# Three edits around one engine's waits in an attention kernel: the order of GpSimd's masking, a half-masked buffer weighed by 64 rows, and the place of an output copy

## The chip, the cores and the metric

The kernel runs on one core of one Trainium2 chip. The metric is the device time of one execution in microseconds (us). Before the change the median of 3 runs is 3242.99 us (3241.14 to 3244.86).

## The reference

The input `x` has 2 batches of 2048 tokens with 1024 features. One layer is computed on it, in fp32:

```
x = x + layernorm(attention(layernorm(x)))
x = x + layernorm(ffn(layernorm(x)))

attention: qkv = h @ w_qkv.T + b_qkv      32 query heads in 8 groups, 32 features each
           q, k = rope(q), rope(k)
           scores = q . k / 32, masked; probs = softmax(scores); ctx = probs @ v
           out = ctx @ w_dense.T + b_dense
mask:      blocks of 64 tokens: key block j is seen from query block i if j <= i and
           (i - j < 16 or (j + 1) % 8 == 0), and no key later than its query
ffn:       base = h @ W_base.T + b_base, plus two of 8 low-rank experts, chosen by a router
```

## The kernel before

The program has three stages, one after the other. `project` computes queries, keys and values and stores them in HBM, each as a high and a low part. `attend` computes the attention. `finish` applies the dense layer, both norms and the expert layer. The change touches `attend` alone.

**Units, phases, slots.** `attend` works through 64 units: 16 pairs of batch and key group, and in each of them 4 query blocks of 512 tokens, called u0 to u3 here (`w % UPB`). A unit is a list of phases, and a phase holds one or two slots (`PLAN`, L642). A slot is one or two pieces `(key, start, mid, end)`: key tile `key` (128 keys) against the query columns `start` to `end` of the unit, for the four heads of the group. Columns `start` to `mid` see all keys of the tile except for causality. Columns `mid` to `end` see only the upper 64 keys of the tile (the mask works in blocks of 64). Where `mid == start` the whole piece is half masked.

**One slot's way.** TensorE computes the transposed scores, keys on the partitions (`scores`, L1139), ScalarE their exponentials into `probs[gs % 4]` (`exponents`, L1013), one instruction for each head and piece. GpSimd sets masked entries to zero (`fix`, L922): the diagonal 128 columns at L934, the half-masked columns at L939. TensorE multiplies the buffer with the values, each head into its own 32 rows of `ps_o` (`weigh_v`, L1153, matmul at L1167).

**The sums of the softmax.** Each slot has a role. TAKEN slots (the first two of a unit) are added by GpSimd into `total` (L954), POOLED slots are added to it by GpSimd (L963), and WEIGHED slots are summed by TensorE with a matrix of ones (`sum_slot`, L1182, matmul at L1176). At the second phase of the next unit TensorE weighs `total` with ones too (`sum_total`).

**Who is ahead of whom.** In phase `k` TensorE issues the scores of phase `k + 1`, mixed with the matmuls for the row maxima of later units (L1117, reduced by VectorE at L1072 and L1076), and then the weighing of phase `k`. So a buffer is filled one phase before it is weighed. GpSimd's order in phase `k` is written out by hand (L968 to L978): in the first phase of a unit it masks the slots of phase `k + 1` and then adds; in the others it does all additions of phase `k` and then masks the slots of phase `k + 1`. Only the last phases of u0 (slots of 256 and 128 columns) and of u1 (the same widths) hold two slots.

**What TensorE waits for.** Before weighing a slot it waits for the masking (`fix_done`), for the exponentials (`exp_done`), and at a unit's first slot for `o_done`: ScalarE must have copied the result of the unit before out of `ps_o` (`out_o`, L991 to L996). ScalarE issues that copy behind the second of the four exponentials of the unit's second slot (`h == 1`, L1039).

Of the kernel before, what the change touches and what calls it, by code (L numbers as in the profile page):

```python
# [31 lines left out]
P = 128  # L32
BATCH, SEQ, HID = 2, 2048, 1024
HEADS, GROUPS = 32, 8
HD = HID // HEADS
# [4 lines left out]
TG = 512  # L40
NTG = BATCH * SEQ // TG
TPG = TG // P
UPB = SEQ // TG
# [597 lines left out]
TAKEN, POOLED, WEIGHED = "first of the sum", "added by GpSimd", "summed by TensorE"  # L641
# [23 lines left out]
def attend(nc, masks, ident, q_hi, q_lo, k_hi, k_lo, v_in, o_out, sum_out, w_dense, w_all, wd, wa, context):  # L665
# [9 lines left out]
    prelude, items_in, phase0 = place_maxima(PHASES, CHUNKS)  # L675
    NPH = len(items_in)
    phase0.append(NPH)
    unit_of = [w for w in range(UNITS) for _ in PHASES[w % UPB]]
    slots_in, slots = [], []
# [5 lines left out]
    slot0 = [slots_in[phase0[w]][0] for w in range(UNITS)] + [NSLOTS]  # L685
    chunk0 = [0, *itertools.accumulate(len(CHUNKS[w % UPB]) for w in range(UNITS))]

    def is_fixed(w, piece):
        key, start, mid, end = piece
        return key >= (w % UPB) * TPG or end > mid  # L690

    fix0 = [0, *itertools.accumulate(sum(is_fixed(w, piece) for piece in pieces) for w, _, pieces, _ in slots)]
    adds, added_by = 0, []
    for gs, (w, k, pieces, role) in enumerate(slots):
        if role == TAKEN:
# [10 lines left out]
    with ExitStack() as ctx:  # L706
# [7 lines left out]
        v_sb = [sb(f"v_a{i}", [P, SEQ // P, HD]) for i in range(2)]  # L714
        ones = sb("ones", [P, HD])
# [190 lines left out]
        @block.gpsimd  # L906
        def _(pool):
            pool.memset(ones[:], 1.0).then_inc(ones_set, 1)
            for j in range(2):
                pool.wait_ge(ones_set, j + 1)  # L910
                pool.memset(kp[j][3 * HD:3 * HD + 1, :].bitcast(F32), 1.0).then_inc(ones_set, 1)
            pool.wait_ge(ones_set, 3)

            def split_low(j):

                _, src, high, low, kept = job_parts(j)
                pool.wait_ge(w_high, j + 1)
                if kept and kept_before(j):
                    pool.wait_ge(wa_stored, kept_before(j))
                pool.tensor_tensor(low, src, high.bitcast(F32), ALU.subtract).then_inc(w_low, 1)  # L920

            def fix(gs):  # L922

                w, _, pieces, _ = slots[gs]
                if fix0[gs + 1] > fix0[gs]:
                    pool.wait_ge(exp_done, (gs + 1) * QPG)
                    pool.sem_inc(passed, 1)
                for piece in pieces:
                    key, start, mid, end = piece
                    if not is_fixed(w, piece):  # L930
                        continue
                    if key >= (w % UPB) * TPG:
                        p = probs[gs % 4][:, :, start:start + P]
                        pool.affine_select(out=p, in_=p, compare_op=ALU.is_ge, fill=0.0, base=0,  # L934
                                           pattern=[[0, QPG], [1, P]], channel_multiplier=-1
                                           ).then_inc(fix_done, 1)
                    else:
                        p = probs[gs % 4][:, :, mid:end]
                        pool.affine_select(out=p, in_=p, compare_op=ALU.is_ge, fill=0.0, base=-BLOCK,  # L939
                                           pattern=[[0, QPG], [0, end - mid]], channel_multiplier=1  # L940
                                           ).then_inc(fix_done, 1)

            def add(gs):

                w, _, pieces, role = slots[gs]
                count = added_by[gs - 1] if gs else 0
                into = total[w % 2]
                if role == TAKEN and gs == slot0[w]:
                    start = slots[gs + 1][2][0][1]
                    if w >= 2:  # L950
                        pool.wait_ge(weighed, phase0[w - 1] + 2)
                    pool.wait_ge(exp_done, (gs + 2) * QPG)
                    pool.wait_ge(fix_done, fix0[gs + 2])
                    pool.tensor_tensor(into[:, :, start:TG], probs[gs % 4][:, :, start:TG],  # L954
                                       probs[(gs + 1) % 4][:, :, start:TG], ALU.add).then_inc(added, 1)
                    if start > 0:
                        pool.tensor_copy(into[:, :, 0:start], probs[gs % 4][:, :, 0:start]).then_inc(added, 1)
                elif role == POOLED:
                    pool.wait_ge(exp_done, (gs + 1) * QPG)
                    pool.wait_ge(fix_done, fix0[gs + 1])  # L960
                    for n, (key, start, mid, end) in enumerate(pieces):
                        pool.wait_ge(added, count + n)
                        pool.tensor_tensor(into[:, :, start:end], into[:, :, start:end],  # L963
                                           probs[gs % 4][:, :, start:end], ALU.add).then_inc(added, 1)

            for gs in slots_in[0]:
                fix(gs)
            for k in range(NPH):  # L968
                if k == phase0[unit_of[k]] and k + 1 < NPH:
                    for gs in slots_in[k + 1]:  # L970
                        fix(gs)
                for gs in slots_in[k]:
                    add(gs)
                if k != phase0[unit_of[k]] and k + 1 < NPH:
                    for gs in slots_in[k + 1]:
                        fix(gs)
                if job_at(k) is not None:
                    split_low(job_at(k))  # L978
            context.low(pool, 0, 0)

        @block.scalar
        def _(act):
# [49 lines left out]
            for k, w in enumerate(unit_of):  # L1032
                for what, unit, _ in items_in[k]:
                    if what == "row":
                        row(unit)
                for gs in slots_in[k + 1] if k + 1 < NPH else ():
                    for h in range(QPG):
                        exponents(gs, h)
                        if h == 1 and w > 0 and k == phase0[w]:  # L1039
                            out_o(w - 1)  # L1040
                        if h == 1 and w > 0 and k == phase0[w] + 2:
                            out_sum(w - 1)
                if job_at(k) is not None:
                    split_high(job_at(k))
# [55 lines left out]
        def _(pe):  # L1100
# [52 lines left out]
            def weigh_v(gs):  # L1153


                w, _, pieces, _ = slots[gs]
                if fix0[gs + 1] > fix0[gs]:
                    pe.wait_ge(fix_done, fix0[gs + 1])
                if gs == slot0[w]:
                    if w % UPB == 0:  # L1160
                        pe.wait_ge(v_in_s[w // UPB % 2], (w // UPB // 2 + 1) * 16)
                    if w > 0:
                        pe.wait_ge(o_done, w)
                pe.wait_ge(exp_done, (gs + 1) * QPG)
                for piece, (key, start, mid, end) in enumerate(pieces):
                    for h in range(QPG):
                        mm = pe.matmul(ps_o[h * HD:(h + 1) * HD, start:end], v_sb[w // UPB % 2][:, key, :],  # L1167
                                       probs[gs % 4][:, h, start:end], start=(gs == slot0[w]),
                                       stop=(gs + 1 == slot0[w + 1] and piece == len(pieces) - 1),
                                       skip_group_check=True, tile_position=(0, h * HD))  # L1170
                return mm

            def weigh_ones(source, start, end, first, last):

                for h in range(QPG):
                    mm = pe.matmul(ps_sum[h * HD:(h + 1) * HD, start:end], ones[:], source[:, h, start:end],  # L1176
                                   start=first, stop=last, skip_group_check=True, tile_position=(0, h * HD))
                return mm

            summed = [False] * UNITS  # L1180

            def sum_slot(gs):  # L1182
                w, _, pieces, _ = slots[gs]
                for key, start, mid, end in pieces:
                    if not summed[w] and w > 0:
                        pe.wait_ge(sum_done, w)
                    mm = weigh_ones(probs[gs % 4], start, end, not summed[w], False)
                    assert summed[w] or (start, end) == (0, TG)
                    summed[w] = True
                return mm  # L1190

            def sum_total(w):
                pe.wait_ge(added, added_by[slot0[w + 1] - 1])
                if not summed[w] and w > 0:
                    pe.wait_ge(sum_done, w)
                return weigh_ones(total[w % 2], 0, TG, not summed[w], True)

            def maxima(some):
                for what, w, c in some:
# [472 lines left out]
```

## Time and profile before

| | us |
|---|---|
| median of 3 runs | 3242.99 |
| the profiled execution, its own time | 3242.61 |
| its span in the trace | 3240.9 |
| TensorE (PE) busy | 3104.2 (96%) |
| VectorE (DVE) busy | 2035.0 (63%) |
| GpSimd (POOL) busy | 1733.7 (53%) |
| ScalarE (ACT) busy | 1359.2 (42%) |

The 1.7 us between span and time of the profiled execution lie around the program. The table is a mean over three stages with different loads; the stage of the change runs from about 620 to 2350 us. Matmuls are pipelined and the ends of them are modelled, so a busy TensorE says that it was fed, and an idle one that it waited.

### The profile page before, as it was taken

What the parts mean: (1) busy time and instruction counts of PE and PEld (TensorE: products, weight loads), DVE (VectorE), ACT (ScalarE), POOL (GpSimd) and SP (SyncE); (2) the same over time, 40 slices, a digit from 0 to 9 for tenths busy, and PEclk for the clock granted to TensorE, in tenths of its full rate; (3) what the DMA queues carried; (4) which work ended last, traced back from release to release, by engine and by line L of the source; (5) the groups of instructions that cost most, each with busy time, mean ns of one, the idle gap of its engine ahead of it and who ended that gap; (6) DMA issues with size and microseconds to landing.
All of it is one profiled execution on the core that took longest, in us unless ns stands there. A gap on an engine that the chain in (4) does not pass through costs nothing. (4 is left out here: it accounts for less than half of the span.)

```text
span 3240.9 us, 51499 instructions
## 1 busy us (share of the span) xinstructions
PE 3104.2 (96%) x18656; PEld 2167.5 (67%) x18656; DVE 2035.0 (63%) x4894; ACT 1359.2 (42%) x3047; POOL 1733.7 (53%) x1059
## 2 busy tenths in 40 slices
PE   6999999799999999999999999999879999999997
PEld 5888888555555555555555555555469998888886
DVE  7677775566666666666666666666335555555554
ACT  3222222156666666666666666666611111111121
POOL 2222222268887887878787888788712222222221
PEclk9999999789999999999999999999989999999999
DMA  5333332413213222223112321231262222222221
GB/s 178 119 117 122 131 111 79 131 31 81 64 32 74 74 57 62 57 68 77 47 52 67 81 64 31 72 77 38 59 207 80 78 79 79 78 78 78 79 78 39
DMA packets 213901, 259.90 MB, mean 80 GB/s; under 512 B 48144, under 2 KB 131472, under 8 KB 213648
## 3 DMA queue, kind: packets, MB, share of 16 engines
q1 hardware_dynamic: 213648, 256.61, 27.9%
q8 instruction: 148, 2.42, 0.3%
q14 instruction: 105, 0.86, 0.1%
HBM read 165.78 MB, written 90.24 MB: 79 GB/s over the span
## 5 line engine op out<-in xcount | busy, mean ns | idle before, releaser
L1023 ACT ACTIVATE probs<-ps_s 128x512 f32<-128x512 f32 (+3 forms) x2368 | 974.7, 499 | 531.8 <-PE ps_s L1149 495.7
L963 POOL TENSOR_TENSOR total<-total,probs 128x2048 f32<-128x2048 f32 (+6 forms) x288 | 809.4, 2811 | 29.4 <-POOL total L963 5.9
L1149 PE MATMUL ps_s<-qp,kp 97*128 97x512 f32 (+3 forms) x2368 | 764.1, 371 | 11.0 <-DMA qp<-max_row 4.5
L1149 PEld LDWEIGHTS ps_s<-qp,kp 97*128 97x128 f32 x2368 | 420.5, 190 | 313.6 <-ACT probs L1023 173.1
L1072 DVE CUSTOM_DVE_ANT_0 masked<-ps_d,mask_diag 128x512 bf16<-128x512 f32 (+3 forms) x686 | 432.4, 636 | 209.0 <-PE ps_d L1117 192.0
L1167 PE MATMUL ps_o<-probs,v_a 128*32 128x512 f32 (+6 forms) x4736 | 474.9, 493 | 39.3 <-POOL probs L934 15.5
L1117 PE MATMUL ps_d<-kp,qp 96*128 96x512 f32 (+3 forms) x1196 | 468.8, 399 | 19.8 <-DMA ident_sb<-ident_dram 15.9
L1076 DVE TENSOR_REDUCE part_max<-ps_d 128x1 f32<-128x512 f32 (+1 forms) x510 | 316.9, 621 | 171.1 <-PE ps_d L1117 168.8
L1373 POOL TENSOR_TENSOR rstd<-var_eps,minus_half_f 128x1 f32<-128x1 f32 x96 | 52.9, 551 | 550.1 <-DVE var_eps L1445 550.1
L324 POOL TENSOR_TENSOR swapped<-swapped,cos_sin 128x512 f32<-128x512 f32 x80 | 128.9, 1611 | 352.7 <-DVE swapped L413 352.7
L954 POOL TENSOR_TENSOR total<-probs 128x1536 f32<-128x1536 f32 (+1 forms) x64 | 275.1, 4298 | 67.1 <-ACT probs L1023 61.7
L934 POOL TENSOR_SCALAR_AFFINE_SELECT probs<-probs 128x512 f32<-128x512 f32 x256 | 162.6, 637 | 249.3 <-ACT probs L1023 249.3
L1117 PEld LDWEIGHTS ps_d<-kp,qp 96*128 96x128 f32 x1196 | 228.9, 192 | 99.0 <-DVE part_max L1072 24.6
L1072 DVE CUSTOM_DVE_ANT_0 masked<-ps_m,mask_diag 128x512 bf16<-128x512 f32 (+3 forms) x338 | 214.9, 636 | 95.4 <-PE ps_m L1117 92.6
L474 PE MATMUL ps_qk<-xt_hi,wqk_hi 128*128 128x512 f32 x640 | 257.0, 401 | 2.1 <-DVE xt_lo L388 1.4
L474 PE MATMUL ps_qk<-xt_hi,wqk_lo 128*128 128x512 f32 x640 | 254.9, 398 | 0.0
L474 PE MATMUL ps_qk<-xt_lo,wqk_hi 128*128 128x512 f32 x640 | 254.0, 397 | 0.0
L1117 PE MATMUL ps_m<-kp,qp 96*128 96x512 f32 (+3 forms) x596 | 238.0, 399 | 1.7 <-DVE part_max L1076 1.1
L1167 PEld LDWEIGHTS ps_o<-probs,v_a 128*32 128x32 f32 x4736 | 106.2, 108 | 190.8 <-issue 95.0
L364 ACT ACTIVATE raw<-ps_qk,bqk 128x512 f32<-128x512 f32 x80 | 55.3, 691 | 395.3 <-PE ps_qk L474 388.6
L1076 DVE TENSOR_REDUCE part_max<-ps_m 128x1 f32<-128x512 f32 (+3 forms) x258 | 160.3, 621 | 93.0 <-PE ps_m L1117 91.9
L581 PE MATMUL ps_d<-wd_hi,ctx_hi 128*128 128x512 f32 x512 | 207.9, 406 | 10.7 <-DVE a_sb L1457 6.6
(136 smaller groups left out, 5285.3 us busy)
## 6 DMA issues: line engine op xcount, KB each, us to landing
qp<-q_hi SPq DMA_DIRECT2D x128, 256.0 KB, 3.9
xin<-x_dram SPq DMA_DIRECT2D x32, 512.0 KB, 4.1
q_hi<-hi SPq DMA_DIRECT2D x64, 256.0 KB, 2.0
q_lo<-lo SPq DMA_DIRECT2D x64, 256.0 KB, 2.4
qp<-q_lo SPq DMA_DIRECT2D x64, 256.0 KB, 4.7
o_all<-o_sb SPq DMA_DIRECT2D x64, 256.0 KB, 3.2
ctx_t<-o_all SPq DMA_DIRECT2D x32, 512.0 KB, 6.4
inv<-inv_sums SPq DMA_DIRECT2D x128, 128.0 KB, 6.0
```

The lines of the kernel that those rows point to most:

```text
L324: pool.tensor_tensor(swapped[r % 2][:], swapped[r % 2][:], cos_sin[j][:, 1, :], ALU.mult).then_inc(sin_done, 1)
L474: mm = pe.matmul(ps_qk[(j * QK_TILES + r) % 4][:], w[:, k, r * P:(r + 1) * P], x_t[j][:, k, :], start=(k == 0 and part == 0), stop=(k == K ...
L581: mm = pe.matmul(bank, parts[x_part][:, k, :], weights[w_part][:, k, cols], start=(j == 0), stop=(last and j == 3 * KC - 1))
L934: pool.affine_select(out=p, in_=p, compare_op=ALU.is_ge, fill=0.0, base=0, pattern=[[0, QPG], [1, P]], channel_multiplier=-1).then_inc(fix ...
L954: pool.tensor_tensor(into[:, :, start:TG], probs[gs % 4][:, :, start:TG], probs[(gs + 1) % 4][:, :, start:TG], ALU.add).then_inc(added, 1)
L963: pool.tensor_tensor(into[:, :, start:end], into[:, :, start:end], probs[gs % 4][:, :, start:end], ALU.add).then_inc(added, 1)
L1023: last = act.activation(probs[gs % 4][:, h, start:end], ps_s[tile % 3][:, start:end], ACT.Exp)
L1072: dve.tensor_tensor_reduce(masked[c // n_seg % 2][:, 0:width], bank[:, 0:width], mask_diag[:, 512 - width:512], 1.0, NEG, ALU.add, ALU.max ...
L1076: dve.reduce_max(part_max[:, h * TPG + tl, seg:seg + 1], bank[:, 0:segments[seg][1]], AX.X).then_inc(reduced, 1)
L1117: pe.matmul(bank[:, 0:width], query(h), k[0:3 * HD, start:start + width], start=True, stop=True).then_inc(chunk_done, 1)
L1149: mm = pe.matmul(ps_s[tile % 3][:, start:end], kp[w // UPB % 2][0:3 * HD + 1, key * P:(key + 1) * P], qp[w % 4][0:3 * HD + 1, h, start:end ...
L1167: mm = pe.matmul(ps_o[h * HD:(h + 1) * HD, start:end], v_sb[w // UPB % 2][:, key, :], probs[gs % 4][:, h, start:end], start=(gs == slot0[w ...
```

## The change

1. **GpSimd's order.** Where a phase has two slots to add, the masking of the next phase's slot now stands between the two additions. It stood behind both.
2. **64 rows.** A half-masked piece in a WEIGHED slot is no longer masked. TensorE multiplies only the partitions 64 to 127 of `probs`, values and ones (`keys_of`), in the array's rows from 64 on. `fix` leaves the piece out, and nothing waits for it. In the plan this is one slot of each u3, its eighth: key tile 3 with all 512 columns.
3. **The output copy.** `out_o` follows the first exponential of the slot, not the second.

```
-    def is_fixed(w, piece):
+    def keys_of(piece, role):
         key, start, mid, end = piece
-        return key >= (w % UPB) * TPG or end > mid
+        return slice(P // 2 if mid == start and role == WEIGHED else 0, P)
+    def is_fixed(w, piece, role):
+        key, start, mid, end = piece
+        return key >= (w % UPB) * TPG or end > mid and keys_of(piece, role).start == 0
...
             for k in range(NPH):
-                if k == phase0[unit_of[k]] and k + 1 < NPH:
-                    for gs in slots_in[k + 1]:
-                        fix(gs)
-                for gs in slots_in[k]:
+                upto = slots_in[k][0] if k == phase0[unit_of[k]] else slots_in[k][0] + max(len(slots_in[k]) - 1, 1)
+                for gs in range(slots_in[k][0], upto):
                     add(gs)
-                if k != phase0[unit_of[k]] and k + 1 < NPH:
-                    for gs in slots_in[k + 1]:
-                        fix(gs)
+                for gs in slots_in[k + 1] if k + 1 < NPH else ():
+                    fix(gs)
+                for gs in range(upto, slots_in[k][-1] + 1):
+                    add(gs)
...
-                        if h == 1 and w > 0 and k == phase0[w]:
+                        if h == 0 and w > 0 and k == phase0[w]:
                             out_o(w - 1)
...
+                    keys = keys_of(pieces[piece], role)
                     for h in range(QPG):
-                        mm = pe.matmul(ps_o[h * HD:(h + 1) * HD, start:end], v_sb[w // UPB % 2][:, key, :],
-                                       probs[gs % 4][:, h, start:end], start=(gs == slot0[w]),
+                        mm = pe.matmul(ps_o[h * HD:(h + 1) * HD, start:end], v_sb[w // UPB % 2][keys, key, :],
+                                       probs[gs % 4][keys, h, start:end], start=(gs == slot0[w]),
                                        stop=(gs + 1 == slot0[w + 1] and piece == len(pieces) - 1),
-                                       skip_group_check=True, tile_position=(0, h * HD))
+                                       skip_group_check=True, tile_position=(keys.start, h * HD))
...
-                    mm = pe.matmul(ps_sum[h * HD:(h + 1) * HD, start:end], ones[:], source[:, h, start:end],
-                                   start=first, stop=last, skip_group_check=True, tile_position=(0, h * HD))
+                    mm = pe.matmul(ps_sum[h * HD:(h + 1) * HD, start:end], ones[keys], source[keys, h, start:end],
+                                   start=first, stop=last, skip_group_check=True,
+                                   tile_position=(keys.start, h * HD))
```

GpSimd around the end of a u0, the second one of the program, before. `probs1` and `probs2` are the last two slots of u0, `probs3` and `probs0` the first two of u1; `total0` is u0's sum, `total1` u1's:

```order
L934 AFFINE_SELECT probs1<-probs1 128x4x128
L934 AFFINE_SELECT probs2<-probs2 128x4x128
L963 TENSOR_TENSOR total0<-total0,probs1 128x4x256
L963 TENSOR_TENSOR total0<-total0,probs2 128x4x128
L934 AFFINE_SELECT probs3<-probs3 128x4x128
L954 TENSOR_TENSOR total1<-probs3,probs0 128x2048
L920 TENSOR_TENSOR wa_sb_lo<-staged,wa_sb_hi 128x580
```

And the same place in the changed kernel:

```order
L940 AFFINE_SELECT probs1<-probs1 128x4x128
L940 AFFINE_SELECT probs2<-probs2 128x4x128
L970 TENSOR_TENSOR total0<-total0,probs1 128x4x256
L940 AFFINE_SELECT probs3<-probs3 128x4x128
L970 TENSOR_TENSOR total0<-total0,probs2 128x4x128
L960 TENSOR_TENSOR total1<-probs3,probs0 128x2048
L926 TENSOR_TENSOR wa_sb_lo<-staged,wa_sb_hi 128x580
```

The masking of `probs3`, which u1's first weighing needs, has moved ahead of the 128-column addition. The end of u1 reads alike.

GpSimd in the later phases of a u3, the first one of the program, before. `probs3` is the seventh slot, `probs0` the eighth (key tile 3, half masked), `probs1` the ninth:

```order
L934 AFFINE_SELECT probs3<-probs3 128x4x128
L939 AFFINE_SELECT probs3<-probs3 128x4x64
L963 TENSOR_TENSOR total1<-total1,probs3 128x4x384
L963 TENSOR_TENSOR total1<-total1,probs3 128x4x64
L939 AFFINE_SELECT probs0<-probs0 128x2048
L934 AFFINE_SELECT probs1<-probs1 128x4x128
L939 AFFINE_SELECT probs1<-probs1 128x4x64
L963 TENSOR_TENSOR total1<-total1,probs1 128x4x256
```

And in the changed kernel:

```order
L940 AFFINE_SELECT probs3<-probs3 128x4x128
L945 AFFINE_SELECT probs3<-probs3 128x4x64
L970 TENSOR_TENSOR total1<-total1,probs3 128x4x384
L970 TENSOR_TENSOR total1<-total1,probs3 128x4x64
L940 AFFINE_SELECT probs1<-probs1 128x4x128
L945 AFFINE_SELECT probs1<-probs1 128x4x64
L970 TENSOR_TENSOR total1<-total1,probs1 128x4x256
```

The masking of `probs0` over 2048 elements is gone, 16 times in the program.

ScalarE at the start of a unit, here the first u1, before. `probs1` is the unit's second slot, `o_sb` the copy of the finished unit:

```order
L1023 ACTIVATE probs1<-ps_s2 128x512
L1023 ACTIVATE probs1<-ps_s0 128x512
L996 ACTIVATE o_sb<-ps_o 128x512
L1023 ACTIVATE probs1<-ps_s1 128x512
L1023 ACTIVATE probs1<-ps_s2 128x512
```

And in the changed kernel:

```order
L1029 ACTIVATE probs1<-ps_s2 128x512
L1002 ACTIVATE o_sb<-ps_o 128x512
L1029 ACTIVATE probs1<-ps_s0 128x512
L1029 ACTIVATE probs1<-ps_s1 128x512
L1029 ACTIVATE probs1<-ps_s2 128x512
```

The copy has moved ahead of one exponential, at each of the 63 unit boundaries.

## Rows read from the trace of the kernel before

**Rows 1.** Windows: stretch, its us, busy us (instructions) per engine, granted clock, DMA share, GB/s.
```profile
0.00:605.00 605.00, 578.34 (x2944) 485.01 (x2944) 417.40 (x635) 143.10 (x231) 146.94 (x95) 0.99 0.35 121
...
1000.00:1400.00 400.00, 391.08 (x2720) 215.31 (x2719) 267.44 (x732) 248.54 (x615) 323.80 (x190) 1.00 0.24 60
...
2370.00:3241.00 871.00, 840.78 (x4272) 756.41 (x4272) 487.18 (x1215) 158.11 (x222) 201.78 (x158) 0.98 0.31 88
```

**Rows 2.** PE's waits, 680 to 2290 us: total us, times, longest.
```profile
PE ps_o L1167 <- POOL probs L934: 14.7, 15, 1.0
PE ps_o L1167 <- POOL probs L939: 7.6, 15, 0.8
PE ps_o L1167 <- ACT o_sb L996: 6.0, 15, 0.4
PE ps_o L1167 <- issue: 4.6, 16, 0.3
PE ps_d L1117 <- DVE part_max L1076: 2.1, 10, 0.2
```

**Rows 3.** Timeline, u0 to u1: start, us, engine, instruction [idle before it, releaser].
```profile
1095.51 1.07 PE L1167 MATMUL ps_o<-probs,v_a 128*32 128x512 f32 x8 [0.99 <-POOL probs L934]
...
1091.03 2.39 POOL L963 TENSOR_TENSOR total<-total,probs 128x1024 f32<-128x1024 f32 x1
1093.59 1.28 POOL L963 TENSOR_TENSOR total<-total,probs 128x512 f32<-128x512 f32 x1 [0.17 <-ACT probs L1023]
1094.83 0.63 POOL L934 TENSOR_SCALAR_AFFINE_SELECT probs<-probs 128x512 f32<-128x512 f32 x1
1095.69 4.58 POOL L954 TENSOR_TENSOR total<-probs 128x2048 f32<-128x2048 f32 x1 [0.23 <-ACT probs L1023]
```

**Rows 4.** The same stretch, ScalarE's timeline: u1's first slot ends, its second begins.
```profile
1091.72 1.11 ACT L1023 ACTIVATE probs<-ps_s 128x512 f32<-128x512 f32 x2
1092.99 1.09 ACT L1023 ACTIVATE probs<-ps_s 128x512 f32<-128x512 f32 x2 [0.17 <-PE ps_s L1149]
1093.97 0.60 ACT L996 ACTIVATE o_sb<-ps_o 128x512 f32<-128x512 f32 x1
```

**Rows 5.** Timeline at the end of the next u1: PE, ScalarE and GpSimd.
```profile
1120.44 1.06 PE L1167 MATMUL ps_o<-probs,v_a 128*32 128x512 f32 x8 [0.29 <-issue]
...
1119.73 0.61 ACT L996 ACTIVATE o_sb<-ps_o 128x512 f32<-128x512 f32 x1
...
1118.53 0.64 POOL L934 TENSOR_SCALAR_AFFINE_SELECT probs<-probs 128x512 f32<-128x512 f32 x1 [0.51 <-ACT probs L1023]
1121.45 4.57 POOL L954 TENSOR_TENSOR total<-probs 128x2048 f32<-128x2048 f32 x1 [2.29 <-ACT probs L1023]
```

**Rows 6.** Timeline at the end of a u3: PE and ScalarE.
```profile
1084.37 1.06 PE L1167 MATMUL ps_o<-probs,v_a 128*32 128x512 f32 x8 [0.41 <-ACT o_sb L996]
...
1082.75 0.88 ACT L1023 ACTIVATE probs<-ps_s 128x384 f32<-128x384 f32 x2 [2.08 <-PE ps_s L1149]
1083.51 0.61 ACT L996 ACTIVATE o_sb<-ps_o 128x512 f32<-128x512 f32 x1
```

**Rows 7.** Timeline in that u3, its eighth slot: PE weighs, GpSimd masks, ScalarE's exponentials.
```profile
1072.92 1.06 PE L1167 MATMUL ps_o<-probs,v_a 128*32 128x512 f32 x8 [0.49 <-POOL probs L939]
1073.81 1.04 PE L1176 MATMUL ps_sum<-probs,ones 128*32 128x512 f32 x8
...
1070.95 1.92 POOL L939 TENSOR_SCALAR_AFFINE_SELECT probs<-probs 128x2048 f32<-128x2048 f32 x1
...
1067.85 2.07 ACT L1023 ACTIVATE probs<-ps_s 128x512 f32<-128x512 f32 x4 [2.45 <-PE ps_s L1149]
```

**Rows 8.** Lines by form on PE: all matmuls of a shape: times, busy us, mean ns.
```profile
L1117 PE MATMUL ps_d<-kp,qp 96*128 96x512 f32 x898 | 370.6, 415 | 2.8 <-DVE part_max L1076 2.1
...
L581 PE MATMUL ps_d<-wd_hi,ctx_hi 128*128 128x512 f32 x494 | 198.9, 403 | 0.0
```

**Rows 9.** Timeline of the last unit, a u3: PE and GpSimd.
```profile
2337.92 1.94 PE L1167 MATMUL ps_o<-probs,v_a 128*32 128x512 f32 x8 [3.64 <-POOL probs L939]
2345.07 0.96 PE L1167 MATMUL ps_o<-probs,v_a 128*32 128x128 f32 x16 [1.26 <-POOL probs L939]
...
2335.95 1.92 POOL L939 TENSOR_SCALAR_AFFINE_SELECT probs<-probs 128x2048 f32<-128x2048 f32 x1
2344.01 0.63 POOL L934 TENSOR_SCALAR_AFFINE_SELECT probs<-probs 128x512 f32<-128x512 f32 x1 [0.79 <-ACT probs L1023]
```

More of the change, by code:

```diff
@@ L686, in attend @@
     chunk0 = [0, *itertools.accumulate(len(CHUNKS[w % UPB]) for w in range(UNITS))]
-    def is_fixed(w, piece):
+    def keys_of(piece, role):
         key, start, mid, end = piece
-        return key >= (w % UPB) * TPG or end > mid
-    fix0 = [0, *itertools.accumulate(sum(is_fixed(w, piece) for piece in pieces) for w, _, pieces, _ in slots)]
+        return slice(P // 2 if mid == start and role == WEIGHED else 0, P)
+    def is_fixed(w, piece, role):
+        key, start, mid, end = piece
+        return key >= (w % UPB) * TPG or end > mid and keys_of(piece, role).start == 0
+    fix0 = [0, *itertools.accumulate(sum(is_fixed(w, piece, role) for piece in pieces)
+                                    for w, _, pieces, role in slots)]
     adds, added_by = 0, []
@@ L922, in fix @@
             def fix(gs):
-                w, _, pieces, _ = slots[gs]
+                w, _, pieces, role = slots[gs]
                 if fix0[gs + 1] > fix0[gs]:
@@ L929, in fix @@
                     key, start, mid, end = piece
-                    if not is_fixed(w, piece):
+                    if not is_fixed(w, piece, role):
                         continue
@@ L960, in add @@
                     pool.wait_ge(fix_done, fix0[gs + 1])
-                    for n, (key, start, mid, end) in enumerate(pieces):
+                    for n, piece in enumerate(pieces):
+                        _, start, _, end = piece
                         pool.wait_ge(added, count + n)
@@ L1153, in weigh_v @@
             def weigh_v(gs):
-                w, _, pieces, _ = slots[gs]
+                w, _, pieces, role = slots[gs]
                 if fix0[gs + 1] > fix0[gs]:
@@ L1165, in weigh_v, with weigh_ones @@
                 for piece, (key, start, mid, end) in enumerate(pieces):
+                    keys = keys_of(pieces[piece], role)
                     for h in range(QPG):
-                        mm = pe.matmul(ps_o[h * HD:(h + 1) * HD, start:end], v_sb[w // UPB % 2][:, key, :],
-                                       probs[gs % 4][:, h, start:end], start=(gs == slot0[w]),
+                        mm = pe.matmul(ps_o[h * HD:(h + 1) * HD, start:end], v_sb[w // UPB % 2][keys, key, :],
+                                       probs[gs % 4][keys, h, start:end], start=(gs == slot0[w]),
                                        stop=(gs + 1 == slot0[w + 1] and piece == len(pieces) - 1),
-                                       skip_group_check=True, tile_position=(0, h * HD))
+                                       skip_group_check=True, tile_position=(keys.start, h * HD))
                 return mm
-            def weigh_ones(source, start, end, first, last):
+            def weigh_ones(source, keys, start, end, first, last):
                 for h in range(QPG):
-                    mm = pe.matmul(ps_sum[h * HD:(h + 1) * HD, start:end], ones[:], source[:, h, start:end],
-                                   start=first, stop=last, skip_group_check=True, tile_position=(0, h * HD))
+                    mm = pe.matmul(ps_sum[h * HD:(h + 1) * HD, start:end], ones[keys], source[keys, h, start:end],
+                                   start=first, stop=last, skip_group_check=True,
+                                   tile_position=(keys.start, h * HD))
                 return mm
@@ L1182, in sum_slot @@
             def sum_slot(gs):
-                w, _, pieces, _ = slots[gs]
-                for key, start, mid, end in pieces:
+                w, _, pieces, role = slots[gs]
+                for piece in pieces:
+                    _, start, _, end = piece
                     if not summed[w] and w > 0:
                         pe.wait_ge(sum_done, w)
-                    mm = weigh_ones(probs[gs % 4], start, end, not summed[w], False)
+                    mm = weigh_ones(probs[gs % 4], keys_of(piece, role), start, end, not summed[w], False)
                     assert summed[w] or (start, end) == (0, TG)
@@ L1195, in sum_total @@
                     pe.wait_ge(sum_done, w)
-                return weigh_ones(total[w % 2], 0, TG, not summed[w], True)
+                return weigh_ones(total[w % 2], slice(0, P), 0, TG, not summed[w], True)
             def maxima(some):
```

## Prediction

> **What bounds the kernel now.** I read the windows by stage first, because the share of busy time over the whole run mixes three stages. In the attention stage TensorE is busy 391.1 of 400 us, GpSimd 323.8, VectorE 267.4, ScalarE 248.5, at full granted clock [rows 1]. So that stage is TensorE's own work plus some 9 us of idle time in 400, and an edit there pays only by what it takes from that idle time or from TensorE's instructions. The other two stages, before 605 and after 2370 us, are untouched.
>
> Next I read TensorE's list of waits in that stage [rows 2]. Four entries hold nearly all of it, each 15 or 16 times, so each is one place in the cycle of four units: masking at L934, 14.7 us; masking at L939, 7.6; the output copy `o_sb`, 6.0; and "issue", 4.6. Together 32.9 us, and the four lie at the places that the three edits touch. The timeline then shows which is which.
>
> - End of u0 [rows 3]: TensorE stands ready at 1095.51 - 0.99 = 1094.52. The mask it needs starts at 1094.83 and ends at 1095.46, behind the additions that began at 1091.03 and 1093.59.
> - Start of u0 after u3 [rows 6]: TensorE waits 0.41 for the copy, which ends at 1084.12; the matmul starts 0.25 later.
> - End of u1 [rows 5]: an idle time of 0.29 is put down to "issue". The mask was done at 1119.17, but the copy ended at 1120.34, 0.10 before TensorE starts. I read it as the copy's wait.
> - Eighth slot of u3 [rows 7]: the exponentials are done at 1069.92. The mask of 2048 elements runs from 1070.95 to 1072.87, and TensorE starts at 1072.92 after 0.49 idle.
>
> **The change part by part.**
>
> *A. Mask between the additions, end of u0.* With one addition ahead of it, the mask starts at 1091.03 + 2.39 = 1093.42; the exponentials it needs ended at 1092.83 [rows 3, 4]. It ends at 1094.05, against TensorE's 1094.52. But by then TensorE is 0.4 us further, from part C in the same unit, while GpSimd's chain of that unit hangs on exponentials issued before that wait and does not move with it. 1094.11 against 1094.05 plus 0.05 of release is no margin at all, so I leave 0.1 us in each of 15 places. The next wait there is the copy: without the third edit it would end at 1094.57 and leave some 0.3 us. With it, it starts one exponential earlier (two take 0.98, so 0.49) and moves with TensorE, since ScalarE waits for the scores there (0.17 idle) [rows 4]: 1094.08 + 0.25 - 0.41 = 1093.92. So 14.7 - 1.5 = **13.2 us**.
>
> The addition that is put behind the mask (1.28 us) ends 0.63 later, at 1095.5, and the next addition began at 1095.69 [rows 3]. That costs nothing. At the end of u1 the mask has to wait for exponentials (0.51 idle) and holds the second addition back to 1119.17; it ends at 1120.45, and the next addition waits for ScalarE until 1121.45 anyway, 2.29 us of idle time [rows 5]. Nothing is gained or lost there: the mask could not start earlier.
>
> *B. The half-masked buffer by 64 rows.* GpSimd loses 16 selects of 1.92 us. On TensorE's path this is the wait of [rows 7], as the exponentials were done 3 us before: **7.6 us** [rows 2]. GpSimd goes on to the ninth slot's mask, which is off TensorE's path. In the last unit, where no maxima fill TensorE, more is gained. GpSimd works without a gap there, then waits 0.79 us for exponentials that are late only because TensorE itself had waited 3.64 us for the big select, and the last weighing at 2345.07 starts behind the last mask [rows 9]. Both go: 1.92 + 0.79 = **2.7 us**.
>
> What 64 rows cost on TensorE no row shows. There are 32 groups of four matmuls (values and ones, 16 units); one group takes 1073.81 - 1072.92 = 0.89 us [rows 7]. Nearest rows: matmuls over 96 rows take 415 ns and over 128 rows 403 ns for 512 columns [rows 8], so time goes by columns, not rows. I take zero. Bounds: if time went by rows, half is saved, 32 x 0.445 = 14 us; if the four heads ran one behind the other, a group would take four times as long, 32 x 2.67 = 85 us more. The Trainium skill (TensorE: Matmul & The Clock Gate, section "Why this matters for your kernels") says that a single matmul over 32 rows takes as long as one over 128, which by itself would give the same zero.
>
> *C. The copy behind the first exponential, start of u0.* It starts one exponential of 384 columns earlier: 1083.51 - 1082.75 is two of them, so 0.38 [rows 6]. 0.03 of the 0.41 stays: 15 x 0.38 = **5.7 us**. The copy's own wait, for TensorE's last weighing of the finished unit, can't hold ScalarE up: that weighing precedes the scores of the exponential which now precedes the copy. Behind the copy the second exponential is 0.6 us late, the last two are not; TensorE needs that score bank again only in the next phase.
>
> *D. The same at the end of u1:* the copy is 0.49 earlier and 0.29 is needed [rows 5]: all **4.6 us**.
>
> Sum: 13.2 + 7.6 + 2.7 + 5.7 + 4.6 = 33.8 us. Against the profiled execution's own 3242.61 (span 3240.9), that is 3208.8 us. The median of the runs, 3242.99, is 0.4 above that execution, so it serves for both.
>
> **The rivals.** About 0.2% (6.5 us) is what a measurement can tell from no change.
>
> *1. Half of it comes back as other waits.* TensorE, 2.1 us further in each of the 16 cycles of four units, meets the next late thing: VectorE's maxima already make it wait 0.2 us at one place [rows 2], and part A has no margin. Against it: VectorE is busy 67% and driven by TensorE's own order, and each engine behind the four places waits for TensorE more than the reverse. Gain 17: 3225.6.
>
> *2. Slower: the four heads lose their overlap at 64 rows.* Everything in the sum happens, and 85 us come on top: 3294. It decides from the length of one group: from 0.89 + 33.8 / 32 = 1.95 us on, the change is slower. For it: no row shows a 64-row matmul of 32 columns. Against it: the heads differ in their 32 columns, before and after, and that is what lets eight records (two for each matmul) fit into 0.89 us now.
>
> *3. Entering and leaving the 64-row shape empties the array.* A burst waits for the matmul ahead of it to run out, at most its length of 0.415 us [rows 8], twice in 16 bursts: 13.3 us back, 3222. In this kernel the burst of that phase holds the one slot alone, values and ones both by 64 rows, and it is entered from and left to 128-column matmuls as before; so I give it little. The Trainium skill (TensorEngine Tiling (Array Packing), section "Tiling Modes") lists 64x32 as a tiling mode beside 128x32 and says that changing the mode drains the engine; the trace's bursts change the mode at both ends already.
>
> *4. Time goes by rows:* 14 us more gained, 3194.6.
>
> *5. The edits don't do what they say,* because the waits named are not the last ones and others of the same length stand behind them: about 3242. The ends computed for A, B and C speak against it.
>
> **How the numbers follow.** Forecast 0.75, rival 1 0.13, rival 2 0.04, rival 3 0.04, rival 4 0.02, rival 5 0.02. Faster: 0.75 + 0.13 + 0.04 + 0.02 = 0.94; same 0.02; slower 0.04. The forecast's own bounds: if all idle time of the 61 waits goes (35.6 with the last unit) and another 0.1 at each, since ends of matmuls are modelled and may hide that much, 41.7 us, 3201. If 0.2 us stay at each of the 61, 21.6 us, 3221. Going to 3223 takes in rival 3 and the better part of rival 1. Range 3201 to 3223.
>
> **What would show it.** In the changed profile's list of TensorE's waits, the masking at the unit's first slot and `o_sb` should be nearly gone, and L939's counterpart too, the busy time in a window of 400 us should be near 399, and the cycle of four units 2.1 us shorter. GpSimd should show 16 instructions fewer and 16 x 1.92 = 30.7 us less. The eight records of a 64-row group should span 0.89 us. A group of 1.9 us or more would prove me wrong by rival 2, busy time that grows without it by rival 3, and a new row of some 15 times 0.5 us or more among the waits by rival 1.

## The result and the profile after

| | before | after |
|---|---|---|
| median, us | 3243.93 (4 runs, 3241.14 to 3245.03) | 3205.59 (4 runs, 3204.66 to 3207.39) |
| the profiled execution, its own time | 3242.61 | 3207.39 |
| its span | 3240.9 | 3205.7 |

The ratio is 0.9886, with a 95% interval of 0.987 to 0.9901: 1.1% faster, 38.3 us by the medians, and 32 to 42 us by the interval. The forecast was 3208.8 us, with 3201 to 3223 as its range.

A window of the changed kernel, columns as in [rows 1]:

```profile
1000.00:1400.00 400.00, 398.24 (x2779) 219.26 (x2778) 271.30 (x737) 254.39 (x628) 324.95 (x192) 1.00 0.25 64
```

In a stretch of 400 us TensorE is busy 398.2 us, where it was 391.1 [rows 1]. Its list of waits in the attention stage up to the last unit, 680 to 2256 us, is now complete with three rows, against [rows 2]:

```profile
PE ps_d L1123 <- DVE part_max L1082: 2.1, 10, 0.2
PE ps_m L1123 <- DVE part_max L1082: 1.1, 5, 0.2
PE ps_s L1155 <- ACT probs L1029: 0.2, 1, 0.2
```

The four waits of 32.9 us are gone. VectorE's wait stands as it was, and one of 0.2 us is new. The timeline at the end of u0, which answers to [rows 3, 4], PE first, then GpSimd, then ScalarE:

```profile
1085.57 1.06 PE L1174 MATMUL ps_o<-probs,v_a 128*32 128x512 f32 x8
...
1082.47 2.39 POOL L970 TENSOR_TENSOR total<-total,probs 128x1024 f32<-128x1024 f32 x1
1084.82 0.63 POOL L940 TENSOR_SCALAR_AFFINE_SELECT probs<-probs 128x512 f32<-128x512 f32 x1
1085.42 1.27 POOL L970 TENSOR_TENSOR total<-total,probs 128x512 f32<-128x512 f32 x1
...
1081.40 1.08 ACT L1029 ACTIVATE probs<-ps_s 128x512 f32<-128x512 f32 x2 [2.31 <-POOL total L963]
1084.61 0.59 ACT L1002 ACTIVATE o_sb<-ps_o 128x512 f32<-128x512 f32 x1
```

The mask ends at 1085.45 and TensorE starts at 1085.57 without idle time: the margin is 0.12 us. The copy ended at 1085.20. On ScalarE a new releaser stands before u1's first exponentials: GpSimd's copy into `total` (L963), which reads the `probs` buffer that this slot fills next. It costs TensorE nothing yet.

The eighth slot of u3, which answers to [rows 7], TensorE alone, since the mask is gone:

```profile
1064.39 1.06 PE L1174 MATMUL ps_o<-probs,v_a 64*32 64x512 f32 x8
1065.28 1.04 PE L1183 MATMUL ps_sum<-probs,ones 64*32 64x512 f32 x8
1066.25 0.28 PE L1142 MATMUL ps_m<-ident_sb,neg_max 128*16 128x128 f32 x1
```

A group of four 64-row matmuls takes 1065.28 - 1064.39 = 0.89 us, as the 128-row group did [rows 7].

### The profile page after: what moved, and what is told of

Its sections match the earlier page's. It is cut to its first block and busy times, and to the rows that moved or that the text cites. A ratio compares the mean times of both kernels' runs of the same rounds, so it can differ in the third digit from the quotient of the medians.

```text
span 3205.7 us, 51451 instructions
## 1 busy us (share of the span) xinstructions
PE 3099.3 (97%) x18656; PEld 2165.6 (68%) x18656; DVE 2036.1 (64%) x4894; ACT 1355.8 (42%) x3047; POOL 1703.9 (53%) x1043
## 5 line engine op out<-in xcount | busy, mean ns | idle before, releaser
L1174 PE MATMUL ps_o<-probs,v_a 128*32 128x512 f32 (+7 forms) x4736 | 474.7, 493 | 5.4 <-POOL probs L945 4.4
L1174 PEld LDWEIGHTS ps_o<-probs,v_a 128*32 128x32 f32 (+1 forms) x4736 | 105.8, 108 | 153.7 <-issue 81.5
```

## The experiments

The three edits are A (mask between the additions), B (64 rows) and C (copy behind the first exponential; the prediction's part D is what C does at the end of u1). Two readings stand against each other in the expectations. By the chained theory the waits hang together: with one gone, TensorE meets what it waits for next, and an edit alone brings less than its row of [rows 2]. By its rival each edit takes exactly its own row. Seven kernels are the changed one with one edit undone, the kernel before with one edit alone, and a control for B's matmuls; an eighth takes up a wait that is left. All medians stand beside a median of the kernel before on the same chip, 3241.26 us for the first four and 3241.82 for the last four, and each gain is counted from it.

**A and B, the copy late again.** One line of the changed kernel:

```
-                        if h == 0 and w > 0 and k == phase0[w]:
+                        if h == 1 and w > 0 and k == phase0[w]:
                             out_o(w - 1)
```

> The changed kernel with the output copy back behind the second exponential (edits A and B, no C). Chained theory: the two copy waits come back (0.41 at the start of u0, 0.29 at the end of u1), and at the end of u0 the mask's wait is replaced by the copy's, some 0.3 to 0.4 us, because the copy ends 0.5 later there. Gain against the kernel before: A about 10, B 8.4 with 2.7 in the last unit: 21, about 3222. Rival, each edit takes exactly its own row: all of the changed kernel's 38 us less 10.6: 27.7, about 3216, and no copy wait at the end of u0.

Measured: 3219.66 us, ratio 0.9932 (0.9918 to 0.9946), a gain of 21.6. That is the chained theory's 21 and not the rival's 27.7. The copy's wait at the end of u0 is smaller than expected: from u0 to u1 it takes 10.32 us here on the mean of 15 cycles, 10.15 in the changed kernel, so 0.17 us and not 0.3 to 0.4.

**A and C, the mask kept.** `keys_of` always returns all rows, so the buffer is masked and weighed whole:

```
-        return slice(P // 2 if mid == start and role == WEIGHED else 0, P)
+        return slice(0, P)
```

> The changed kernel with the half-masked buffer masked and weighed by 128 rows as before (A and C, no B). Both theories: the wait at the eighth slot of u3 is back at 0.5 us and that of the last unit at 3.6; 38 less 8.4 less 2.7: a gain of 27, about 3217. If the 64-row matmul cost or saved time of its own, the gain would be off by that: 14 us more lost if a 64-row group took half the time.

Measured: 3215.2 us, ratio 0.9917 (0.9904 to 0.9931), a gain of 26.1, near the 27 expected. One row came back among TensorE's waits:

```profile
PE ps_o L1174 <- POOL probs L945: 7.4, 15, 0.8
```

**B and C, GpSimd's order as before.** The loops over `add` and `fix` are those of the kernel before.

> The changed kernel with GpSimd's order as before (B and C, no A). Chained theory: GpSimd's work in u0 hangs on exponentials issued before the copy's wait, so what C gains at the start of u0 (0.4 us) is lost again in the mask's wait at the end of u0, which grows from 1.0 to 1.4 us. Gain: B 11, C 0, the copy at the end of u1 5.8: 17, about 3226. Rival, each edit takes its own row: the mask's wait stays 1.0 us; gain 38 less 15: 23, about 3220.

Measured: 3226.04 us, ratio 0.9952 (0.9939 to 0.9964), a gain of 15.2. The mask's wait did grow:

```profile
PE ps_o L1175 <- POOL probs L940: 19.2, 15, 1.3
```

It is 1.3 us at the longest, not 1.0, and 19.2 / 15 = 1.28 on the mean. So B and C without A give less than B and C's own rows hold.

**All 128 rows, unmasked.** This is the control for the price of the 64-row shape:

```
-        return slice(P // 2 if mid == start and role == WEIGHED else 0, P)
+        return slice(0, P)
...
-        return key >= (w % UPB) * TPG or end > mid and keys_of(piece, role).start == 0
+        return key >= (w % UPB) * TPG or end > mid and not (mid == start and role == WEIGHED)
```

> The changed kernel, but the half-masked buffer of u3 is weighed by all 128 rows without having been masked: the mask of these columns is left out of the computation. If a 64-row group takes what a 128-row group takes: within 2 us of the changed kernel's 3205.6. If 64 rows save time (time by rows) it is slower than the changed kernel by up to 14 us; if entering and leaving the 64-row shape costs a drain, faster by up to 13 us. A group of four matmuls takes 0.89 us at either size by my theory.

Measured: 3206.52 us, ratio 0.989 (0.9877 to 0.9904), a gain of 34.7, against the changed kernel's 38.3. The intervals overlap, so the place in the timeline has to decide:

```profile
1062.08 0.96 PE L1174 MATMUL ps_o<-probs,v_a 128*32 128x384 f32 x16
1065.51 1.07 PE L1174 MATMUL ps_o<-probs,v_a 128*32 128x512 f32 x8
1066.39 1.04 PE L1183 MATMUL ps_sum<-probs,ones 128*32 128x512 f32 x8
1067.37 0.28 PE L1142 MATMUL ps_m<-ident_sb,neg_max 128*16 128x128 f32 x1
```

The burst before it starts 1065.51 - 1062.08 = 3.43 us earlier, the group takes 0.88, and the matmul behind the two groups starts 0.98 after the second. In the changed kernel the same three distances are 3.43 (from 1060.96 to 1064.39), 0.89 and 0.97. Entering the 64-row shape, running it and leaving it cost nothing and save nothing here; what B gains, it gains by the mask that isn't run. Neither rival 3 (a drain for the shape) nor rival 4 (time by rows) is left. The Trainium skill says that a single matmul over 32 rows takes as long as one over 128 (TensorE: Matmul & The Clock Gate, section "Why this matters for your kernels"). For 64 rows these 0.89 us agree with it; no run here has 32.

**A alone.** The kernel before with the new loops:

```
-                if k == phase0[unit_of[k]] and k + 1 < NPH:
-                    for gs in slots_in[k + 1]:
-                        fix(gs)
-                for gs in slots_in[k]:
+                upto = slots_in[k][0] if k == phase0[unit_of[k]] else slots_in[k][0] + max(len(slots_in[k]) - 1, 1)
+                for gs in range(slots_in[k][0], upto):
                     add(gs)
...
+                for gs in range(upto, slots_in[k][-1] + 1):
+                    add(gs)
```

> The kernel before with GpSimd's new order alone (A). Chained theory: at the end of u0 the mask is done some 0.45 us before TensorE arrives, and the output copy is what comes last: 0.3 to 0.4 us of the 1.0 stay as the copy's wait. Gain about 10: 3233.5. Rival, it takes its own row: 15, 3228.5. The waits of the eighth slot, of the start of u0 and of the end of u1 stay.

Measured: 3229.45 us, ratio 0.9961 (0.9948 to 0.9975), a gain of 12.4, between the two expectations. The direction is the chained theory's: a wait is left, and it is the copy's. Its rows at the end of u0, PE and ScalarE:

```profile
1091.20 1.07 PE L1174 MATMUL ps_o<-probs,v_a 128*32 128x512 f32 x8 [0.15 <-issue]
...
1090.50 0.60 ACT L1002 ACTIVATE o_sb<-ps_o 128x512 f32<-128x512 f32 x1
```

Only 0.15 us is left, because from the copy's end to TensorE's start it took 1091.20 - 1091.10 = 0.10 us. I had taken the 0.25 of the start of u0 [rows 6].

**C alone.** The kernel before with `h == 0`.

> The kernel before with the output copy behind the first exponential alone (C). Chained theory: the copy's waits go at both places, but the 0.4 us gained at the start of u0 reappear in the mask's wait at the end of u0 (1.0 becomes 1.4), since GpSimd's chain there did not get earlier. Gain 16 x 0.36 = 6: 3238. Rival, it takes its own rows: 10.6 to 12: 3232, with the mask's wait still 1.0.

Measured: 3235.03 us, ratio 0.998 (0.9971 to 0.9989), a gain of 6.8: the chained theory's 6, not the rival's 10.6 to 12. Its rows, the starts of u0 and u1 on PE, and GpSimd between:

```profile
1081.59 1.06 PE L1167 MATMUL ps_o<-probs,v_a 128*32 128x512 f32 x8
...
1093.09 1.06 PE L1167 MATMUL ps_o<-probs,v_a 128*32 128x512 f32 x8 [1.30 <-POOL probs L934]
...
1082.64 0.63 POOL L934 TENSOR_SCALAR_AFFINE_SELECT probs<-probs 128x512 f32<-128x512 f32 x1 [3.58 <-ACT probs L1023]
1083.46 3.46 POOL L954 TENSOR_TENSOR total<-probs 128x1536 f32<-128x1536 f32 x1 [0.18 <-POOL probs L934]
1091.18 1.27 POOL L963 TENSOR_TENSOR total<-total,probs 128x512 f32<-128x512 f32 x1 [0.17 <-POOL total L963]
1092.40 0.63 POOL L934 TENSOR_SCALAR_AFFINE_SELECT probs<-probs 128x512 f32<-128x512 f32 x1
```

The chain is to be read backwards: TensorE waits 1.30 us for the mask at 1092.40, which stands behind GpSimd's additions without a gap over 0.2 us back to 1082.64, where GpSimd waited for ScalarE's exponentials of u0's second slot. Those four exponentials and the copy take the same time together in either order, so the last of them ends no earlier. TensorE came earlier, the mask did not.

**B alone.** The kernel before with `keys_of` and its users.

> The kernel before with the 64-row weighing alone (B). Both theories: 15 x 0.5 us at the eighth slot of u3 go, and some 2.7 in the last unit; 8 to 11 us: 3233 to 3236. The other three waits stay as before. By the rival that the next engine takes a wait's place, one of them grows by what is won.

Measured: 3231.99 us, ratio 0.9968 (0.9956 to 0.9981), a gain of 9.8. The other three waits stayed:

```profile
PE ps_o L1175 <- POOL probs L940: 14.2, 15, 1.0
PE ps_o L1175 <- ACT o_sb L1003: 5.6, 14, 0.5
PE ps_o L1175 <- issue: 4.4, 15, 0.3
```

**The chain, place by place.** One cycle of four units in four kernels: TensorE's starts at the eighth slot of u3, then u0's, u1's and u2's first weighing. The four starts of before stand in [rows 3] and [rows 5 to 7]; the slot ahead of the eighth, from the same timeline:

```profile
1068.93 0.96 PE L1167 MATMUL ps_o<-probs,v_a 128*32 128x384 f32 x16
```

Changed kernel, the rows at u3's seventh slot, u0 and u2 (eighth slot and u1 stand above):

```profile
1060.96 0.96 PE L1174 MATMUL ps_o<-probs,v_a 128*32 128x384 f32 x16
...
1075.44 1.07 PE L1174 MATMUL ps_o<-probs,v_a 128*32 128x512 f32 x8
...
1110.11 1.07 PE L1174 MATMUL ps_o<-probs,v_a 128*32 128x512 f32 x8
```

C alone, eighth slot and u2; A alone, eighth slot, u0 and u2:

```profile
1070.54 1.06 PE L1167 MATMUL ps_o<-probs,v_a 128*32 128x512 f32 x8 [0.49 <-POOL probs L939]
...
1117.64 1.06 PE L1167 MATMUL ps_o<-probs,v_a 128*32 128x512 f32 x8
```

```profile
1069.46 1.07 PE L1174 MATMUL ps_o<-probs,v_a 128*32 128x512 f32 x8 [0.49 <-POOL probs L945]
...
1080.90 1.06 PE L1174 MATMUL ps_o<-probs,v_a 128*32 128x512 f32 x8 [0.39 <-ACT o_sb L1002]
...
1116.11 1.06 PE L1174 MATMUL ps_o<-probs,v_a 128*32 128x512 f32 x8 [0.30 <-issue]
```

The differences of these starts, in us:

| from, to | before | A | C | all three |
|---|---|---|---|---|
| u3's seventh to eighth slot | 3.99 | | | 3.43 |
| eighth slot to u0 | 11.45 | 11.44 | 11.05 | 11.05 |
| u0 to u1 | 11.14 | 10.30 | 11.50 | 10.13 |
| u1 to u2 | 24.93 | 24.91 | 24.55 | 24.54 |

A alone takes 0.84 a cycle. C alone takes 0.40 and 0.38 and gives 0.36 back between them, at the place that is A's. Together they take 1.01 there. So A and C need each other: alone 12.4 and 6.8, 19.2 in sum, and 26.1 together. B adds 0.56 a cycle with or without the others: alone, too, it takes 3.43 us from the seventh slot to the eighth (1067.00 to 1070.43 in its timeline). A cycle of the changed kernel is 0.56 + 0.40 + 1.01 + 0.39 = 2.36 us shorter.

The other cycles agree. From this eighth slot to the last unit's first weighing (its rows stand below) lie the other three places twelve times and the eighth slot eleven times. TensorE takes 2312.20 - 1072.92 = 1239.28 us for that before and 2275.97 - 1064.39 = 1211.58 in the changed kernel, 27.70 less; 12 x 1.80 + 11 x 0.56 makes 27.76.

**The wait that is left: the last unit.** In the changed kernel TensorE's last weighing waits for the last mask, behind two additions of GpSimd, 4.24 us:

```profile
2301.59 0.96 PE L1174 MATMUL ps_o<-probs,v_a 128*32 128x256 f32 x16
2306.18 1.72 PE L1174 MATMUL ps_o<-probs,v_a 128*32 128x128 f32 x16 [3.62 <-POOL probs L945]
...
2300.93 4.24 POOL L970 TENSOR_TENSOR total<-total,probs 128x1024 f32<-128x1024 f32 x2
```

The eighth kernel lets TensorE sum that one slot:

```
-        slots += [(w, k, pieces, role) for pieces, role in phase]
+        slots += [(w, k, pieces, WEIGHED if w == UNITS - 1 and k == phase0[w] + 8 else role) for pieces, role in phase]
```

> The changed kernel with the ninth slot of the last unit summed by TensorE (8 more matmuls of ones by 0.9 us for a group) and not added by GpSimd, whose two additions of 4.3 us stand ahead of the last mask. If GpSimd's additions are what the last weighing waits for (3.6 us in the changed kernel), that wait goes and 0.9 come on top: 2.7 us faster than the changed kernel, about 3203, which the trace's end of the attention stage must show, as the time alone can hardly tell it. Rival: the last mask waits for exponentials anyway, and nothing is gained: 3205.6 to 3206.5.

Measured: 3200.95 us (3199.5 to 3201.82, 4 runs), ratio 0.9872 (0.9859 to 0.9886), 40.9 us below the kernel before beside it, where the changed kernel was 38.3 below its own. The two intervals overlap, so the trace has to decide. TensorE's starts from that unit's first weighing on, the last row being the first matmul of the dense layer; first the changed kernel, then the eighth:

```profile
2275.97 1.07 PE L1174 MATMUL ps_o<-probs,v_a 128*32 128x512 f32 x8 [0.86 <-POOL probs L940]
...
2314.20 0.79 PE L581 MATMUL ps_d<-wd_hi,ctx_hi 128*128 128x512 f32 x1 [4.09 <-POOL ctx_lo L556]
```

```profile
2277.33 1.06 PE L1174 MATMUL ps_o<-probs,v_a 128*32 128x512 f32 x8 [0.87 <-POOL probs L940]
...
2302.39 0.96 PE L1174 MATMUL ps_o<-probs,v_a 128*32 128x256 f32 x16
...
2304.60 0.96 PE L1174 MATMUL ps_o<-probs,v_a 128*32 128x128 f32 x16 [0.49 <-POOL probs L945]
...
2311.26 0.50 PE L581 MATMUL ps_d<-wd_hi,ctx_hi 128*128 128x512 f32 x1 [4.08 <-POOL ctx_lo L556]
```

From the burst of 256 columns to that of 128 it is 2.21 us, in the changed kernel 4.59: 2.4 us less, near the 2.7 expected. From the unit's first weighing to the dense layer it is 33.93 against 38.23: 4.3 us less, so 1.9 more than the wait (the last section says from where). By its trace this version is faster than the changed kernel; its median is lower too, but that alone would not show it.

## Why the prediction was right

- **What bounds the stage** was right: TensorE's own work, and idle time at four places. All four waits went, and nothing of their size took their place, so rival 1 and rival 5 fall. Rivals 2 and 4 fall with the 0.89 us of a 64-row group, rival 3 with the 3.43 before it and the 0.97 behind it.
- **A** was put at 13.2 us, 0.88 a cycle; the place shows 1.01. The 0.1 us that I left there for want of margin was not lost: the mask came 0.12 ahead. That the mask needs C, and C needs the mask, was in the working (a third of a microsecond of the copy's wait would stay without C), and the single kernels show it, with 0.15 us in place of 0.3.
- **B** was put at 7.6 us, 0.51 a cycle; the place shows 0.56. **C** 0.38, shown 0.40. **D** 0.29, shown 0.39, so "issue" was the copy's wait, as read.
- **The last unit** was put at 2.7 us, and that was twice too much. From u3's first weighing to the last one it took 2345.07 - 2312.20 = 32.87 us before (the rows below, and [rows 9]) and 2306.18 - 2275.97 = 30.21 after: 2.66, as forecast. But TensorE's 3.64 us of waiting did not vanish; 3.62 of it now stand ahead of the last weighing, and the work behind that wait runs at the lower clock (the last section). From the last weighing to the dense layer it took 2351.73 - 2345.07 = 6.66 before and takes 8.02 now. So from u3's first weighing to the dense layer it took 39.53 before and 38.23 after: 1.3 us won. That this wait would move and what it would cost there was not in the prediction.

```profile
2312.20 1.06 PE L1167 MATMUL ps_o<-probs,v_a 128*32 128x512 f32 x8 [0.89 <-POOL probs L934]
...
2351.73 0.80 PE L581 MATMUL ps_d<-wd_hi,ctx_hi 128*128 128x512 f32 x1 [4.09 <-POOL ctx_lo L556]
```

- **The sum was too small**, 33.8 where the medians show 38.3. The interval of 32 to 42 us holds both, so it is the starts that tell them apart. 15 cycles of 2.36 us make 35.4, where parts A to D had 31.1. Of these 4.3 us, 1.8 were taken off in the working and not lost after all: 1.5 for want of margin in A, 0.3 as the rest of C's wait. The other 2.5 come from adding up idle times, 32.9 us in [rows 2], where the distances between starts shrank by more: 0.56 for an idle time of 0.49 at B, 0.39 for 0.29 at D. An idle time is counted from a matmul's modelled end. The text named this as a bound of the range and did not put it into the sum. With the 1.3 us of the last unit the starts give 36.7 us up to the dense layer. So the forecast came close in part because two errors had opposite signs: the cycles were put too low, the last unit too high.
- By the profiled executions alone the gain is 35.2 us, 3 less than by the medians. The timelines of the last stage show where (the dense layer's second tile and the first product with the expert weights, before and then after): at the second tile TensorE is 2372.31 - 2333.68 = 38.6 us ahead (1.1 of it won since the dense layer's start, where no edit was made), and from there to the end of the span it takes 872.0 us, where it took 868.6. TensorE waits longer there for the loads of the last stage's weights, 2.50 us where it was 0.71 at the first of them. The run profiled is the longest of the four. The eight kernels of the experiments, whose last stage is the same, take 868.4 to 870.7 us for this stretch, so the 3.4 us seem to belong to this one execution and not to the edits. Why these loads were later in it was not tried.

```profile
2372.31 0.77 PE L581 MATMUL ps_d<-wd_hi,ctx_hi 128*128 128x512 f32 x1 [6.58 <-DVE a_sb L1457]
2387.86 0.41 PE L581 MATMUL ps_ra<-wa_hi,x_hi 128*128 128x384 f32 x1 [0.71 <-DMA wa_lo<-wa_kept_lo]
```

```profile
2333.68 0.76 PE L581 MATMUL ps_d<-wd_hi,ctx_hi 128*128 128x512 f32 x1 [6.00 <-DVE a_sb L1466]
2351.07 0.41 PE L581 MATMUL ps_ra<-wa_hi,x_hi 128*128 128x384 f32 x1 [2.50 <-DMA wa_lo<-wa_kept_lo]
```

- GpSimd has 16 instructions and 29.8 us fewer, as written down (30.7).

## What to carry to other kernels

Before an in-order engine's wait is removed, work out for that very moment what else the waiting instruction needs: here a mask from one engine and a copy from another ended 0.9 us apart. The mask's edit brought 12.4 us alone and 19.3 beside the copy's, the copy's 6.8 alone and 13.7 beside the mask's. An engine that comes earlier at one place meets helpers whose chains hang on an older event and did not move; the gain is then given back at the next place where it needs them. For the size of a gain take distances between starts of the same two instructions, not the idle times, where the ends are modelled, and take them up to the start of the next stage: a wait can move, as in the last unit, and cost more where it then stands.

## What was not expected

The last wait cost more than its length. Windows of TensorE at the end of the attention stage (stretch, its us, busy us (instructions), granted clock, DMA share, GB/s), first the kernel before, then the changed kernel, then the eighth:

```profile
2338.00:2342.00 4.00, 4.00 (x22) 0.67 0.00 0
2342.00:2347.00 5.00, 3.50 (x55) 1.00 0.00 0
```

```profile
2306.00:2309.00 3.00, 2.82 (x32) 0.51 0.00 0
...
2314.00:2319.00 5.00, 4.80 (x11) 0.50 0.00 0
```

```profile
2304.50:2307.00 2.50, 2.40 (x40) 1.00 0.00 0
...
2311.00:2316.00 5.00, 4.74 (x14) 0.66 0.00 0
```

After 3.62 us of waiting the granted clock was 0.51 of full, that is 1.2 GHz, and the same burst of 16 records took 1.72 us where it took 0.96 at 1.00. Before, the wait of 3.64 us lay two bursts earlier [rows 9]; the clock was down behind it too, 0.67 on the mean, but back at 1.00 for the last burst. In the eighth kernel TensorE waited 0.49 us and kept 2.4 GHz through that burst, and the first matmuls of the dense layer found 0.66 on the mean and not 0.50. From that burst's start to the dense layer's it took 6.66 us against 8.02, so 1.36 of the 1.9 us beyond the wait lie behind it. The other 0.5 lie ahead of the burst of 256 columns, at the seventh slot: there TensorE waits 0.50 us for a mask in the changed kernel and not in the eighth. That is not the edit's doing, since it comes and goes without it: the kernel with all 128 rows shows the wait, and the one with B and C, whose code for this unit is the changed kernel's, does not. So the edit was worth some 3.7 us. The prediction took waits in the last unit at their length.
